# Expert blocks of 128 rows instead of 256, the first product one block ahead, and row buffers of their own for the last two chunks

### What does this kernel compute?

```python
mod = (_silu(c) @ wmod).reshape(8, 6, 1, -1)
sa, ca, ga, sb, cb, gb = (mod[:, i] for i in range(6))   # ga, gb kept away from zero
h = _layernorm(x) * (1 + ca) + sa
x = x + ga * attn(h)
h = _layernorm(x) * (1 + cb) + sb
...
logits = xf @ router_w.T
probs = softmax(logits)
top_v, top_i = top_k(probs, 2)
top_v = top_v / sum(top_v)
...
for e in range(8):
    h = gelu(xf @ w1r[:, e, :], approximate=False)      # 1024 -> 2048
    out = out + gate[:, e:e + 1] * (h @ w2r[e])          # 2048 -> 1024
x = x + gb * out
```

### What does the change do?

The expert half gets 39 slots of up to 128 rows (20 from the front, 19 from the back) in place of 23 of up to 256. The first product now has the rows stationary and 512 weight columns moving, so its result has tokens on the partitions; 16 transposes by TensorE and two copies by VectorE a slot bring it into the form that the second product needs. The first product of slot s+1 is issued ahead of the second product of slot s, the gathers of rows and first weights run three slots ahead, and there are four buffers for gathered rows and for results. The rows of chunks 14 and 15 get buffers of their own (`rowl`), and the positions (`posi`) four buffers. The row indices of slot 0 are computed ahead of the tables (`gidx0`), the wait for the weight copies moves behind the first gathers, and the loads of slot 1's first weights move from ahead of the last scatters to behind the gather of slot 0's rows.

```diff
-NSLOT = 23
-NQA = 12
+NSLOT = 39
+NQA = 20
...
-                            in_=row[c % 2].bitcast(I32), in_offset=None).then_inc(d_sc[c % 2], 16)
+                            in_=(row[c % 2] if c < 14 else rowl[c - 14]).bitcast(I32), in_offset=None).then_inc(d_sc[c % 2], 16)
...
-                g.wait_ge(t_g, 64)
-                first_w1(1, range(2))
                 g.wait_ge(d_xr, 16 * 15)
...
-                g.wait_ge(d_pre, 16 * 2 * NPRE)
-                g.wait_ge(v_tab, 1)
+                g.wait_ge(v_g0, 1)
                 g.wait_ge(d_sc[0], 32 * 8)
                 g.wait_ge(d_sc[1], 32 * 8)
                 gather_rows(0)
+                g.wait_ge(t_g, 64)
+                first_w1(1)
+                g.wait_ge(v_tab, 1)
                 gather_rows(1)
-                first_w1(1, range(2, 4))
-                g.wait_ge(t_out, 32)
+                gather_rows(2)
                 first_w2(1)
+                g.wait_ge(d_pre, 16 * 2 * NPRE)
+                for j in range(4):
+                    g.wait_ge(t_w1, j + 1)
+                    gather_w1(2, j)
...
                 for s in range(NSLOT):
+                    if s + 3 < NSLOT:
+                        if s > 0:
+                            g.wait_ge(t_T2, s)
+                            g.wait_ge(v_meta, s)
+                        gather_rows(s + 3)
+                        for j in range(4):
+                            g.wait_ge(t_w1, 4 * (s + 1) + j + 1)
+                            gather_w1(s + 3, j)
                     if s + 2 < NSLOT:
-                        g.wait_ge(t_T2, 2 * s + 2)
-                        g.wait_ge(v_meta, s + 1)
-                        gather_rows(s + 2)
-                        for j in range(4):
-                            g.wait_ge(t_w1, 8 * s + 2 * j + 2)
-                            gather_w1(s + 2, j)
                         for j in range(4):
                             g.wait_ge(t_w2, 4 * s + j + 1)
                             gather_w2(s + 2, j)
-                    g.wait_ge(v_yb, 4 * s + 4)
+                    g.wait_ge(v_yb, 2 * s + 2)
                     if s > 0:
-                        g.wait_ge(d_sa[(s - 1) % 2], 32 * ((s - 1) // 2 + 1))
...
+                        g.wait_ge(d_sa[(s - 1) % 2], 16 * ((s - 1) // 2 + 1))
+                    g.indirect_dma_start(
+                        out=y_d, out_offset=bass.IndirectOffsetOnAxis(sidx[:, s % 4:s % 4 + 1], 0),
+                        in_=yb[s % 4], in_offset=None,
+                        compute_op=ALU.add).then_inc(d_sa[s % 2], 16)
...
+                def first_product(s, j):
...
+                    if 4 * s + j >= 3:
+                        pe.wait_ge(a_he, 4 * s + j - 2)
+                    for k in range(8):
+                        w0 = j * 4096 + k * 512
+                        mm = pe.matmul(R[(4 * s + j) % 3], hT2[q][:, k * 128:(k + 1) * 128],
+                                       w1q[q][:, w0:w0 + 512], start=(k == 0), stop=(k == 7))
+                    mm.then_inc(t_w1, 1)
+
+                def hidden_transposes(s, u):
+                    pe.wait_ge(a_he, 4 * s + 2 * u + 2)
+                    if s > 0:
+                        pe.wait_ge(v_heT, 2 * (s - 1) + u + 1)
+                    transposes(Th2[u], he[s % 2], 8, 8 * u).then_inc(t_The, 1)
+
+                def second_product(s):
...
                     for f in range(16):
-                        if f % 2 == 0:
-                            pe.wait_ge(a_he, 8 * s + f // 2 + 1)
+                        if f % 8 == 0:
+                            pe.wait_ge(v_heT, 2 * s + f // 8 + 1)
...
+                        for hf in range(2):
+                            w0 = f * 1024 + hf * 512
+                            mm = pe.matmul(Y2[hf], heT[:, f * 128:(f + 1) * 128],
+                                           w2q[q][:, w0:w0 + 512], start=(f == 0), stop=(f == 15))
...
+                for s in range(NSLOT):
+                    if s + 1 < NSLOT:
+                        pe.wait_ge(v_hT2, s + 2)
+                        first_product(s + 1, 0)
+                        hidden_transposes(s, 0)
+                        first_product(s + 1, 1)
+                        hidden_transposes(s, 1)
+                        first_product(s + 1, 2)
+                        if s + 2 < NSLOT:
+                            slot_transposes(s + 2)
+                        first_product(s + 1, 3)
+                    else:
+                        hidden_transposes(s, 0)
+                        hidden_transposes(s, 1)
+                    second_product(s)
...
                 def normalize2(c):
                     ve.wait_ge(a_r2, c + 1)
-                    if c > 1:
+                    if 1 < c < 14:
                         ve.wait_ge(d_sc[c % 2], 32 * (c // 2))
                         ve.wait_ge(t_Th, c - 1)
-                    ve.tensor_scalar(out=row[c % 2][:, 0:1024], in0=xres if c < 15 else xln,
+                    ve.tensor_scalar(out=(row[c % 2] if c < 14 else rowl[c - 14])[:, 0:1024], in0=xres if c < 15 else xln,
```

More of the change, by code:

```diff
@@ L140, in build_program @@
         w2q = [wv, wo]
[L141 to L148, removed]
@@ L170, in build_program @@
-        okb, _ = at("okb", 24, F32, o_qe + 4384)
+        yb = [at("yb%d" % i, 1024, F32, o_U + i * 4096)[0] for i in range(4)]
+        gbs, _ = at("gbs", 1024, F32, o_U + 8192)
+        he = [at("he%d" % i, 2048, BF16, o_Sb + i * 4096)[0] for i in range(2)]
+        heT, _ = at("heT", 2048, BF16, o_ez)
+        rowg = [at("rg%d" % i, ROW, BF16, o_qeT + i * 2080)[0] for i in range(4)]
+        hT2 = [at("hT2%d" % i, 1024, BF16, o_xres + i * 2048)[0] for i in range(2)]
+        rowl = [at("rowl%d" % i, ROW, BF16, o_qe + i * 2080)[0] for i in range(2)]
@@ new lines, in build_program, with tab @@
+        ta, _ = at("ta", 320, F32, o_Sb)
+        tb_, _ = at("tb", 320, F32, o_Sb + 1280)
+        tplace = [o_xn]
+        def tab(nm, cols, dt=F32):
+            t, _ = at(nm, cols, dt, tplace[0])
+            tplace[0] += (cols * 4 + 31) // 32 * 32
+            return t
+        cntn, nb, cum, sta = tab("cntn", 8), tab("nb", 8), tab("cum", 8), tab("sta", 8)
+        na, isb, pos, okb = tab("na", 1), tab("isb", 40), tab("pos", 40), tab("okb", 40)
+        es, sst, rem, ofs = tab("es", 40), tab("sst", 40), tab("rem", 40), tab("ofs", 40)
@@ L173, in build_program @@
+        chg, wof, gix = tab("chg", 40), tab("wof", 40), tab("gix", 40)
+        val, pad = tab("val", 40), tab("pad", 40)
+        gidx, widx = tab("gidx", 40, I32), tab("widx", 160, I32)
+        gate, geq, sidx = tab("gate", 4), tab("geq", 4), tab("sidx", 4, I32)
+        val0, gidx0 = tab("val0", 1), tab("gidx0", 1, I32)
+        assert tplace[0] <= o_xn + 4096
         mst1 = [wo[:, k * 2048:(k + 1) * 2048] for k in range(8)]
@@ L196, in build_program @@
         T = ps("T", [128, 1024], BF16)[:, :]
-        Tx = [T, R[2].bitcast(BF16)]
-        W2B = [SA, SB, OB[0], OB[1]]
+        Th2 = [OB[0].bitcast(BF16), OB[1].bitcast(BF16)]
+        Y2 = [SA, SB]
         d_c = sem("d_c")
@@ L217, in build_program @@
         d_sc = [sem("d_sc0"), sem("d_sc1")]
-        d_row = [sem("d_row0"), sem("d_row1")]
+        d_row = [sem("d_row%d" % j) for j in range(4)]
         d_w1 = [[sem("d_w1%d%d" % (q, j)) for j in range(4)] for q in range(2)]
@@ L249, in build_program @@
         t_T2 = sem("t_T2")
+        t_The = sem("t_The")
         t_w1 = sem("t_w1")
@@ L283, in build_program @@
         v_yb = sem("v_yb")
+        v_heT = sem("v_heT")
+        v_g0 = sem("v_g0")
         v_self = sem("v_self")
@@ L437, in gather_rows @@
                 def gather_rows(s):
[L438 to L443, removed]
+                    c = ORDER[s]
+                    g.indirect_dma_start(
+                        out=rowg[s % 4].bitcast(I32), out_offset=None, in_=rows_d,
+                        in_offset=bass.IndirectOffsetOnAxis(gidx[:, c:c + 1] if s > 0 else gidx0, 0),
+                        bounds_check=rows_end, oob_is_err=False).then_inc(d_row[s % 4], 16)
                 def gather_w1(s, j):
@@ L480, in _ @@
                             gather_w2(s + 2, j)
-                    g.wait_ge(v_yb, 4 * s + 4)
+                    g.wait_ge(v_yb, 2 * s + 2)
                     if s > 0:
-                        g.wait_ge(d_sa[(s - 1) % 2], 32 * ((s - 1) // 2 + 1))
[L484 to L491, removed]
+                        g.wait_ge(d_sa[(s - 1) % 2], 16 * ((s - 1) // 2 + 1))
+                    g.indirect_dma_start(
+                        out=y_d, out_offset=bass.IndirectOffsetOnAxis(sidx[:, s % 4:s % 4 + 1], 0),
+                        in_=yb[s % 4], in_offset=None,
+                        compute_op=ALU.add).then_inc(d_sa[s % 2], 16)
+                g.wait_ge(d_sa[0], 16 * 20)
+                g.wait_ge(d_sa[1], 16 * 19)
             @block.tensor
@@ L761, in _ @@
                 pe.wait_ge(v_xn2, 15)
-                transposes(T, row[0], 8).then_inc(t_Th, 1)
```

(170 more changed lines are left out.)

115 lines of the change are left out of this document (26 added, 89 removed).

### What does the profiler show before the change?

How to read it: one execution, slowest core, us unless ns; L and a number is a source line. 1 busy time by engine, 2 the same in 40 slices (tenths; PEclk the granted TensorE clock), 3 DMA queues, 4 the chain that set the end, 5 groups by cost and what they waited for, 6 DMA issues and landing times.

```text
span 1608.7 us, 25700 instructions; the slowest of 8 cores (1593.5 to 1608.7 us)
## 1 busy us (share of the span) xinstructions
PE 1320.6 (82%) x8907; PEld 773.5 (48%) x8907; DVE 638.2 (40%) x1736; ACT 453.3 (28%) x889; POOL 449.5 (28%) x500
## 2 busy tenths in 40 slices
PE   0328598888999999999830289999999999999995
PEld 0113244444444444444410157676676766767663
DVE  0103366665666666666512522223213232222320
ACT  1114254544555545444500012111121111211110
POOL 4000011211111111111221315444454444544411
PEclk9967799999999999999965599999999999999998
DMA  9998788999998989798999473595692396422713
GB/s 172 174 183 139 118 106 124 131 128 132 141 145 137 140 131 145 130 135 128 129 179 166 90 133 67 139 296 143 179 344 42 57 320 188 67 41 45 245 28 53
DMA packets 58749, 224.76 MB, mean 140 GB/s; under 512 B 23901, under 2 KB 24285, under 8 KB 47872
## 3 DMA queue, kind: packets, MB, share of 16 engines
q0 software_dynamic: 50848, 196.46, 68.1%
q1 hardware_dynamic: 7776, 26.65, 5.9%
HBM read 398.76 MB, written 92.34 MB: 305 GB/s over the span
## 4 chain that ended last, share of the span: by engine, by line
PE 64%; DMA 15%; DVE 7%; another core or an unknown queue 5%; issue 5%; POOL 2%; ACT 1%; DVEq 0%; ACTq 0%; POOLq 0%; SPq 0%
PE R L815 20%; PE R L571 13%; PE O L839 10%; DMA xres<-x 7%; PE SA L839 5%; PE SB L839 5%; PE R L578 5%; DMA y<-xres 3%; PE T L546 2%; DMA wo<-wmod 2%; DMA xrows<-row,posi 1%; DVE h2T L1042 1%; DMA wo<-WoutT 1%; DVE U L1024 1%
## 5 line engine op out<-in xcount | busy, mean ns | idle before, releaser
L977 ACT ACTIVATE heT<-R 128x512 bf16<-128x512 f32 x184 | 109.9, 597 | 574.1 <-PE R L815 540.4
L815 PE MATMUL R<-hT2a,wqk 128*128 128x256 bf16 x1536 | 172.5, 275 | 3.7 <-DVE hT2a L1368 3.7
L815 PEld LDWEIGHTS R<-hT2a,wqk 128*128 128x128 bf16 x1536 | 151.6, 99 | 25.2 <-issue 4.2
L571 PE MATMUL R<-wqk,hT 128*128 128x512 bf16 x512 | 132.2, 412 | 37.8 <-ACT kd L921 21.0
L815 PE MATMUL R<-hT2b,wg 128*128 128x256 bf16 x1408 | 155.5, 273 | 0.0
L400 POOL DMA_INDIRECT xrows<-row,posi x32 | 32.4, 1012 | 437.9 <-DVE posi L1144 387.8
L815 PEld LDWEIGHTS R<-hT2b,wg 128*128 128x128 bf16 x1408 | 137.8, 98 | 18.3
L571 PE MATMUL R<-wg,hT 128*128 128x512 bf16 x512 | 119.8, 383 | 17.8 <-DMA wg<-WgT 17.8
L571 PE MATMUL R<-wv,hT 128*128 128x512 bf16 x512 | 120.0, 383 | 15.5 <-DMA wv<-WvT 15.5
L578 PE MATMUL R<-wo,ogT 128*128 128x512 bf16 x496 | 116.4, 389 | 11.2 <-DMA wo<-WoutT 9.6
L839 PE MATMUL O<-wv,heT 128*128 128x512 bf16 x384 | 115.1, 382 | 0.0
(11 more groups left out here) (221 smaller groups left out, 2072.9 us busy)
## 6 DMA issues: line engine op xcount, KB each, us to landing
w1b<-w1t POOLq DMA_DIRECT2D x48, 512.0 KB
w2b<-w2t POOLq DMA_DIRECT2D x48, 512.0 KB
xln<-x SPq DMA_DIRECT2D x17, 512.0 KB, 29.9
xres<-x SPq DMA_DIRECT2D x15, 512.0 KB
y<-xres SPq DMA_DIRECT2D x15, 512.0 KB, 10.4
wo<-wmod POOLq DMA_DIRECT2D x8, 768.0 KB, 85.3
wo<-wmod POOLq DMA_DIRECT2D x8, 512.0 KB, 24.5
wqk<-WqkT POOLq DMA_DIRECT2D x8, 512.0 KB, 46.2
```

Source lines behind the costliest of these rows:

```text
L571: mm = pe.matmul(bank, hT[:, k * 128:(k + 1) * 128], w[:, k * 2048 + off:k * 2048 + off + 512], start=(k == 0), stop=(k == 7))
L815: mm = pe.matmul(R[fp % 2][:, u * 256:(u + 1) * 256], w1q[q][:, w0:w0 + 128], hT2[q][:, k * 256:(k + 1) * 256], start=(k == 0), stop=(k == 7))
L977: act.activation(out=heT[:, fp * 512:(fp + 1) * 512], in_=R[fp % 2], func=AF.Gelu).then_inc(a_he, 1)
```

### What were the times without the change?

| what | before |
|---|---|
| time, median of 3 runs | 1617.27 us (1611.11 to 1620.27) |
| time of the profiled execution | 1610.37 us |
| its span, slowest core (fastest) | 1608.7 us (1593.5) |
| TensorE busy | 1320.6 us, 82% |
| VectorE busy | 638.2 us, 40% |
| ScalarE busy | 453.3 us, 28% |
| GpSimd busy | 449.5 us, 28% |
| DMA | 224.76 MB, mean 140 GB/s |

### What was expected?

From 946 us on TensorE was taken to bound the kernel. Sum: 1617 - 60 (blocks) - 15 (earlier start) + 10 (stalls) = 1552, say 1550 us, range 1515 to 1585.

### What happened to the run time?

Change in run time: -4.0%.

The changed kernel takes 1551.98 us (median of four runs, 1547.38 to 1574.52); the kernel before, timed along with it, 1614.19 us (1610.67 to 1620.27). The ratio is 0.9601, with a 95% interval of 0.9548 to 0.9654: 4.0% faster. In some executions one die ran at a lower clock or some cores fell behind; such executions are left out of every ratio, and dies at a lower clock out of every mean by core.

The account below looks back on a forecast made before the run.

Parts of the forecast that it names:

- The block term: Expert half: 39 blocks at 15.5 us with gaps, 604 us, against 23 at 28.9 us, 664 us; saves about 60 us.
- The start: Between the halves: both row-buffer waits (36.4, 23.2 us) go, first product some 25 us earlier, 15 us counted as kept.
- The stall term: Expert half, weight reloads: two close expert changes of 16 MB need about 45 us, 40 to 55 available; 10 us charged.
- GpSimd's room: Expert half: GpSimd issues 10 indirect transfers a block at 1.1 us, 11 us of 15.5, enough room, just.
- The way to the other side: Expert half: weight reloads and serial scatters end last, 18 us a block, 98 us more, about 1640 us; slower given 0.04.

### Why was the prediction right, and which of its terms were off?

**The main cause** is that the expert half is 39 blocks of 15.15 us instead of 23 of 28.68: 590.9 us of TensorE time in place of 659.6, 69 us less, because 4,992 padded rows are worked on instead of 5,888 while TensorE stays full. With the 39 blocks and their lead alone (the first product of a block issued ahead of the second product of the block before), and the earlier start undone, the four cores whose TensorE shows no unexplained gaps (below) ended 56 us earlier than with the kernel before. With the whole change and only the rows of blocks 1 and 2 requested ahead of block 1's weights, which took the same time as the change, they ended 72 us earlier. By the time of the slowest core the 39 blocks alone gave 2% (ratio 0.9806, 0.9704 to 0.9908).

The rows fell by 15% and TensorE's time by 10%, so a row got dearer. The 16 transposes of the hidden rows that each block now needs, at the 0.056 us of a transpose in the trace, are about 16 x 0.056 x 39 = 35 us, an estimate, out of the 100 us that 15% of 659.6 would be.

**The block term was a little small.** The prediction counted 15.5 us a block with gaps and 60 us saved. A block is 64 matmuls and 24 transposes back to back, 15.15 us, and 69 us are saved: with the lead gelu and VectorE's copies cost TensorE no time. Without the lead, and all else as changed, the gap-free cores gain 20 us instead of 72. On one core the block's period was then 15.82 us, 26 us more for 39 blocks, and TensorE waited 34.3 us for rows that came late. About 14 of the 20 are the earlier start, so small blocks without the lead gained next to nothing here; the waits for rows are in part the price of an order of requests that was written for the lead, and no run adapts it.

**The start had the right size at the end, partly by luck.** The prediction took away two waits for row buffers, said that the first product would come some 25 us earlier, and counted 15 as kept. It came 36 us earlier on average (875.8 for 911.6 us), and 14.5 were left by block 2 on one core (927.89 us with the change, 942.39 with the early start undone): more was gained and more given back. The cause was only in part the one named. With row buffers of their own put into the kernel before, and nothing else, the waits of 36.4 and 23.2 us were gone, but the first product came only 9.3 us earlier, since TensorE then stood 40 to 45 us (before: 13 to 16) for the weights of a modulation product that comes ahead of the last chunks' routing in its order. With the row buffers taken out of the changed kernel it came 8.4 us later. The other 27 us belong to the rest of the earlier start: the routing ahead of that product, the first row indices ahead of the tables, and the order of the requests. No run takes these apart.

What holds TensorE back after the first block are the transfers: it waited 14.40 us for the rows of block 1, requested behind that block's first weights, and 6.09 for the gather of block 2's first weights. That is not quite what the prediction said, which had block 1 wait for its weights, but it is the same queue: with the rows requested ahead of the weights block 1 began 15 us earlier, block 2 at 929.13 us, and the time did not change (1553.66 us). The Trainium skill, page "DMA: Bandwidth & Descriptors", section "Two DMAs through the same engine are not ordered", says that descriptors within one queue of one engine start in order. The trace is in line with it: TensorE waits 14.40 us for a small gather requested behind 4 MB, and that wait moves when the gather goes first.

**The stall term had a fair size, and another loss was missing beside it.** The prediction charged 10 us for reloads of weights at expert changes. With no reloads at all the four cores without gaps ended at 1512.3 us on average, 13 us before those of the kernel with the rows requested first. In the changed kernel core 4 waited 11.9 us in four waits for rows, and core 7 ran at 100% for 300 us through the reloads. So about 69 + 14 - 12 = 71 us were due, an estimate from these rows, and the gap-free cores gained 72. What the prediction did not have is why the time fell by only 62 us, and core 1, the slowest, gained only 51. Core 1 ended 41 us after core 7. Its TensorE stood idle for 24 us between 1000 and 1500 us, 17 of them in gaps that nothing in the profile releases and 7 waiting for rows, and lost clock behind them. The largest of these waits (total, times, longest):

```profile
PE T L547 <- issue: 7.4, 16, 1.0
PE T L547 <- DMA rg<-xrows,gidx: 7.2, 3, 3.7
PE R L803 <- issue: 6.5, 16, 0.8
```

The reloads do not explain the lag of the slowest core: without any, it still ended at 1545.6 us, 31 us or more after cores 0 to 3, and a profile of that kernel, of a longer execution, has 64.5 us of such gaps on one core at a DMA share of 0.28. That the sum came within 2 us of the time is luck: a block term taken 9 us too small and the missing gaps offset each other. GpSimd's room, "enough, just", held: a weight gather took 0.99 us, ten issues fit into 15.15 us, and core 7 at 100% shows that they kept up.

**The way to the other side**, blocks of 18 us because weight reloads and the serial scatters end last, did not come: even without the lead a block's period was 15.82 us between two starts, outside the waits for rows. (The 98 us that it adds to 1550 give about 1650 us, not the 1640 written there.)

**What stays open** is where the gaps come from. They sit mostly on one die: above all on cores 0, 1 and 3 in the profile of the changed kernel (2 us on core 2, none on cores 4 to 7), on some of cores 4 to 7 in those of the kernel before (7 us on core 7) and of the experiments, and there are more of them in the kernels with 39 blocks. No run here tells their cause.

### What carries over to other kernels?

Where TensorE is full, halving a padded block pays by the rows that fall away, less what the smaller block adds: here 15% fewer rows gave 10% less time. It paid with something else issued between a block's two products; without that lead, and the requests left as they were, almost nothing was left. Before a wait in the chain is counted as a gain, look at what stands behind it: 60 us of waits taken out gave 9, because TensorE's order held another wait in store, and reordering requests in a full queue moved the wait and saved nothing. Read a kernel on eight cores core by core; here the slowest core showed 51 us of a saving that four others had at 84.

### What was not expected of the hardware?

TensorE can stand still inside a series of matmuls whose operands have long been there. The timeline of core 1 after, in the last part of a first product and the transposes behind it:

```profile
1010.92 0.59 PE L803 MATMUL R<-wg,hT 128*128 128x512 bf16 x2
1011.93 0.38 PE L803 MATMUL R<-wg,hT 128*128 128x512 bf16 x1 [0.41 <-issue]
1012.68 0.59 PE L803 MATMUL R<-wg,hT 128*128 128x512 bf16 x2 [0.37 <-issue]
...
1016.40 0.37 PE L547 MATMUL T<-consb,rg 128*128 128x128 bf16 x2 [0.24 <-issue]
1016.57 3.20 PE L803 MATMUL R<-wg,hT 128*128 128x512 bf16 x8
```

Each gap is 0.2 to 0.4 us, and right after them eight matmuls take 3.20 us where they take 1.89 elsewhere: they cost more than their own length. The granted clock of 1000 to 1020 us on that core is 0.91, against 1.00 on core 7, so some of it was spent at the lower level of 1.2 GHz (columns as in the stretches above):

```profile
1000.00:1020.00 20.00, 17.85 (x90) 8.01 (x88) 5.64 (x17) 2.36 (x5) 13.84 (x14) 0.91 0.49 109
```

The Trainium skill, page "Runtime: NRT & Kernel Launch", section "Instruction fetch mechanics", says that an engine's sequencer fetches its instructions by a DMA queue of its own while it executes, at a cost that is mostly hidden. Whether the gaps have to do with that no run here shows; the trace has the 16 KB transfers of instructions between 950 and 1500 us no slower on core 1 (median 1.00 us) than on core 7 (0.97), which has none of these gaps.
